# Token blocks 3 to 7 projected inside the attention, over one shared PSUM bank

### What does this kernel compute?

```python
x = x + _L0_attn_ref(_layernorm(x, axis=-1), ...)
...
q = (x @ Wq.T).reshape(bsz, seqlen, H, HD).transpose(0, 2, 1, 3)      # 16 heads of 16
k = (x @ Wk.T)...                                                     # 4 heads
v = (x @ Wv.T)...
v_g = jax.nn.sigmoid((x @ Wg.T)...)
v = v * v_g
q, k = _rms_norm(q), _rms_norm(k)
q, k = _apply_rotary(q, cos, sin), _apply_rotary(k, cos, sin)
q = q * q_gain.astype(q.dtype)[None, :, None, None]
...
a1 = _causal_attn(q1, k1, v1, scale, mask)      # q, k split in halves of 8
a2 = _causal_attn(q2, k2, v2, scale, mask)
y = jnp.concatenate([a1 - lp * a2, a1 + lp * a2], axis=-1)
return y @ Wo.T
```

### Which lines change?

`project` handles blocks 0 to 2 only, and the rows of the first two steps are loaded after block 0 instead of block 1. Blocks 3, 4, 5, 6 and 7 are cut into nine pieces of TensorE work each (two groups of four transposes, four projections of 128 tokens, three groups of four transposes), placed at fixed units of the attention: they begin in steps 8, 10, 12, 14 and 24 and end in the step after. Accumulation uses one bank; the other (SPARE) is used by turns and pieces, one after the other. VectorE copies the pieces out of it. The inverse roots of layernorm and RMS norm are computed on VectorE by a shift and three Newton steps instead of ScalarE's Sqrt, the sigmoid from ScalarE's Exp; ScalarE's other copies and its squares go to VectorE. GpSimd computes one half of the rotation and issues the stores of q and k. In VectorE's program copy_out and normalise stand ahead of the cut of the diagonal.

```diff
+PRE = 3
...
-                    if b == 0 and j == 1:
-                        sp.wait_ge(parts_out, 16 + 2 * OUT_DMAS * 16)
+                    if j == 0:
+                        sp.wait_ge(parts_out, 16 + OUT_DMAS * 16)
                         for n in range(2):
                             load_rows(sp, rows, q_parts, k_parts, n, rows_in)
-            sp.wait_ge(parts_out, 16 + BLOCKS * OUT_DMAS * 16)
+            sp.wait_ge(parts_out, 16 + PRE * OUT_DMAS * 16)
...
-        ACC = 2 * S_BUFS
+        ACC, SPARE = 2 * S_BUFS, 2 * S_BUFS + 1
...
+        FIRST_STEPS = {PRE + x: n for x, n in enumerate((8, 10, 12, 14, 24))}
+        at_unit = {("turn", n): last[n] + TURN for n in range(len(STEPS))}
+        for i, n in FIRST_STEPS.items():
+            at_unit |= {("x", i, c): first[n] + 6 + 2 * c for c in range(DC)}
+            at_unit |= {("qkvg", i, t): first[n] + 11 + 3 * t for t in range(BT)}
+            at_unit |= {("f", i, g): first[n + 1] + 11 + 2 * g for g in range(3)}
+        uses = sorted(at_unit, key=lambda use: at_unit[use])
+        place = {use: x for x, use in enumerate(uses)}
+        late = sorted(FIRST_STEPS)
...
                 sp.wait_ge(s_rdy, PAIRS * first[n - 1])
+                if b * BPB + J in late:
+                    sp.wait_ge(b_out, (late.index(b * BPB + J) + 1) * OUT_DMAS * 16)
                 load_rows(sp, rows, q_parts, k_parts, n, rows_in)
+                for i in late:
+                    if FIRST_STEPS[i] == n:
+                        if i > PRE:
+                            sp.wait_ge(spare_rdy, place["x", i - 1, 0] + 1)
+                        sp.dma_start(p_x, x_dram[:, i * BT:(i + 1) * BT, :]).then_inc(b_x_in, 16)
+            sp.wait_ge(b_out, len(late) * OUT_DMAS * 16)
...
+        @block.gpsimd
+        def _(pool):
+            pool.wait_ge(b_const_in, 16 * B_CONSTS)
+            for x, i in enumerate(late):
+                pool.wait_ge(b_qn, x + 1)
+                heads = "p t (h d) -> p t h d"
+                qn, rb = p_qn.rearrange(heads, d=HD), p_rb.rearrange(heads, d=HD)
+                for h, o in ((0, 1), (1, 0)):
+                    done = nc.gpsimd.tensor_tensor(
+                        rb[:, :, :, h * HALF:(h + 1) * HALF], qn[:, :, :, o * HALF:(o + 1) * HALF],
+                        p_rot[:, i * BT:(i + 1) * BT, None, HD + h * HALF:HD + (h + 1) * HALF]
+                        .to_broadcast([P, BT, NORMED, HALF]), ALU.mult)
+                done.then_inc(b_rb, 1)
+                b, tok = i // BPB, slice(i % BPB * BLK, (i % BPB + 1) * BLK)
+                for c in range(2):
+                    pool.wait_ge(b_lo, x * 3 + c + 1)
+                    for slot, part in enumerate(Q_SLOTS):
+                        nc.gpsimd.dma_start(q_parts[b, c * 16:(c + 1) * 16, slot, :, tok],
+                                            p_outq[:, part, c, :].bitcast(F32)).then_inc(b_out, 16)
+                pool.wait_ge(b_lo, x * 3 + 3)
+                for slot, part in enumerate(K_SLOTS):
+                    nc.gpsimd.dma_start(k_parts[b, :, slot, :, tok], p_outk[:, part].bitcast(F32)).then_inc(b_out, 16)
...
+                    for x, i in enumerate(late):
+                        if t == first[FIRST_STEPS[i] + 1] + 2:
+                            act.wait_ge(b_raw, (x + 1) * BT)
+                            nc.scalar.activation(p_sg, p_raw[:, :, QK + KV:COLS], ACT.Exp,
+                                                 scale=-1.0).then_inc(b_exp, 1)
...
-                nc.vector.tensor_copy(outT[:], psum[:, ACC + n % 2, :]).then_inc(ot_rdy, 1)
+                nc.vector.tensor_copy(outT[:], psum[:, ACC, :]).then_inc(ot_rdy, 1)
...
+            def rsqrt(x, y, spare):
+                bits = y.bitcast(mybir.dt.int32)
+                then(nc.vector.tensor_scalar(bits, x.bitcast(mybir.dt.int32), 1, None, ALU.logical_shift_right))
+                then(nc.vector.tensor_scalar(bits, bits, -1, 0x5F3759DF, ALU.mult, ALU.add))
+                for _ in range(3):
+                    then(nc.vector.tensor_tensor(spare, y, y, ALU.mult))
+                    then(nc.vector.scalar_tensor_tensor(out=spare, in0=spare, scalar=-0.5, in1=x, op0=ALU.mult,
+                                                        op1=ALU.mult))
+                    then(nc.vector.scalar_tensor_tensor(out=y, in0=spare, scalar=1.5, in1=y, op0=ALU.add,
+                                                        op1=ALU.mult))
+            def project_block(x, i, v, u):
+                heads = "p t (h d) -> p t h d"
+                if v == 2:
+                    dve.wait_ge(b_x_in, 16 * (x + 1))
+                    for t in range(BT):
+                        done = nc.vector.bn_stats(p_stats[:, t, :], p_x[:, t, :])
+                    then(done)
+                if v == 3:
+                    for t in range(BT):
+                        done = nc.vector.bn_aggr(p_mv[:, t, :], p_stats[:, t, :])
+                    then(done)
+                    then(nc.vector.tensor_scalar(p_var, p_mv[:, :, 1], LN_EPS, None, ALU.add))
+                    rsqrt(p_var, p_rstd, p_half[:, 0:BT])
+                if v == 5:
+                    for t in range(BT):
+                        done = nc.vector.tensor_scalar(p_xn[:, t, :], p_x[:, t, :], p_mv[:, t, 0:1], p_rstd[:, t:t + 1],
+                                                       ALU.subtract, ALU.mult)
+                    then(done)
+                for c in range(DC):
+                    if v == 7 + 2 * c:
+                        dve.wait_ge(spare_rdy, place["x", i, c] + 1)
+                        nc.vector.tensor_copy(p_xnT[:, c, :], psum[:, SPARE, :]).then_inc(spare_used, 1)
+                for t in range(BT):
+                    if v == 12 + 3 * t:
+                        dve.wait_ge(spare_rdy, place["qkvg", i, t] + 1)
+                        nc.vector.tensor_copy(p_raw[:, t, :], psum[:, SPARE, 0:COLS]).then_inc(spare_used, 1)
+                        dve.wait_ge(spare_used, place["qkvg", i, t] + 1)
+                        dve.sem_inc(b_raw, 1)
+                raw, rr = p_raw[:, :, 0:QK], p_rr.rearrange("p (t h) -> p t h", h=NORMED)
+                if u == 2:
+                    then(nc.vector.tensor_tensor(p_ra, raw, raw, ALU.mult))
+                if u == 3:
+                    then(nc.vector.tensor_reduce(p_ss, p_ra.rearrange("p t (h d) -> p (t h) d", d=HD), AX.X, ALU.add))
+                    then(nc.vector.tensor_scalar(p_ss, p_ss, 1.0 / HD, RMS_EPS, ALU.mult, ALU.add))
+                if u == 5:
+                    rsqrt(p_ss, p_rr, p_half)
+                if u == 6:
+                    if not x:
+                        dve.wait_ge(b_const_in, 16 * B_CONSTS)
+                    then(nc.vector.tensor_tensor(rr[:, :, 0:HEADS], rr[:, :, 0:HEADS],
+                                                 p_gain[:, None, :].to_broadcast([P, BT, HEADS]), ALU.mult))
+                    nc.vector.tensor_tensor(p_qn.rearrange(heads, d=HD), raw.rearrange(heads, d=HD),
+                                            rr[:, :, :, None].to_broadcast([P, BT, NORMED, HD]),
+                                            ALU.mult).then_inc(b_qn, 1)
+                if u == 7:
+                    dve.wait_ge(b_qn, x + 1)
+                    then(nc.vector.tensor_tensor(
+                        p_ra.rearrange(heads, d=HD), p_qn.rearrange(heads, d=HD),
+                        p_rot[:, i * BT:(i + 1) * BT, None, 0:HD].to_broadcast([P, BT, NORMED, HD]), ALU.mult))
+                if u == 10:
+                    dve.wait_ge(b_rb, x + 1)
+                    then(nc.vector.tensor_tensor(p_f, p_ra, p_rb, ALU.add))
+                if u == 11:
+                    dve.wait_ge(b_exp, x + 1)
+                    then(nc.vector.tensor_scalar(p_sg, p_sg, 1.0, 3e38, ALU.add, ALU.min))
+                    then(nc.vector.reciprocal(p_sg.rearrange("p t n -> p (t n)"), p_sg.rearrange("p t n -> p (t n)")))
+                for g in range(3):
+                    if u == 12 + 2 * g:
+                        if x:
+                            dve.wait_ge(b_out, x * OUT_DMAS * 16)
+                        bank = psum[0:P if g < 2 else KV, SPARE, :]
+                        hi, lo = (p_outq[:, part, g, :] if g < 2 else p_outk[:, part, :] for part in range(PARTS))
+                        dve.wait_ge(spare_rdy, place["f", i, g] + 1)
+                        then(nc.vector.tensor_copy(hi, bank))
+                        nc.vector.tensor_tensor(lo, bank, hi.bitcast(F32), ALU.subtract).then_inc(spare_used, 1)
+                        dve.wait_ge(spare_used, place["f", i, g] + 1)
+                        dve.sem_inc(b_lo, 1)
+                if u == 13:
+                    for t in range(BT):
+                        at = (i * BT + t) * KV_HEADS * VC2
+                        done = nc.vector.tensor_tensor(
+                            V[:, at:at + KV_HEADS * VC2].rearrange("p (n c) -> p n c", c=VC)[:, :, 0:HALF],
```

(123 more changed lines are left out.)

### Where does the old version spend its time?

The page is one execution under the profiler, slowest core; times in us unless marked ns, Lnnn a source line. Parts: engine busy times, 40 slices in busy tenths (PEclk is TensorE's granted clock), DMA queues, the critical chain, the costliest instruction groups (busy, mean ns, idle before and its releaser), DMA issues. The chain is left out here.

```text
span 1583.9 us, 27285 instructions
## 1 busy us (share of the span) xinstructions
PE 1244.9 (79%) x9888; PEld 549.7 (35%) x9888; DVE 609.1 (38%) x1580; ACT 1225.3 (77%) x1476; POOL 180.3 (11%) x176
## 2 busy tenths in 40 slices
PE   4555388888888888888888888888884937999997
PEld 2333132222222222232222222222223827888654
DVE  4766273322221211155332222112112679566376
ACT  1433399999999999999999999999992610788411
POOL 3112000000000000000000000000000000555475
PEclk9977599999999999999999999999996955899999
DMA  4454342222232330023142233023007320455544
GB/s 138 136 182 146 127 128 70 65 54 54 57 75 57 67 67 2 27 77 106 59 107 54 54 67 67 19 49 67 1 13 256 106 89 1 142 159 157 113 141 143
DMA packets 78743, 138.65 MB, mean 88 GB/s; under 512 B 19888, under 2 KB 43952, under 8 KB 76464
## 3 DMA queue, kind: packets, MB, share of 16 engines
q1 hardware_dynamic: 65168, 112.91, 24.9%
q0 software_dynamic: 8064, 23.08, 5.5%
q10 hardware_dynamic: 5408, 1.26, 0.4%
HBM read 97.35 MB, written 39.85 MB: 87 GB/s over the span
## 5 line engine op out<-in xcount | busy, mean ns | idle before, releaser
L522 ACT ACTIVATE a_probs<-psum 128x1024 f32<-128x1024 f32 x1088 | 999.2, 1130 | 2.6 <-PE psum L655 2.4
L680 PE MATMUL psum<-a_probs,V 128*32 128x512 f32 (+3 forms) x5120 | 582.0, 540 | 2.9 <-DVE a_probs L564 2.6
L564 DVE TENSOR_TENSOR a_probs<-a_probs,a_cap 128x256 f32<-128x256 f32 x512 | 198.9, 423 | 645.0 <-ACT a_probs L522 643.4
L655 PE MATMUL psum<-q_rows,k_rows 32*128 32x512 f32 (+3 forms) x2560 | 276.8, 447 | 179.7 <-ACT a_probs L522 163.4
L655 PEld LDWEIGHTS psum<-q_rows,k_rows 32*128 32x128 f32 x2560 | 116.7, 184 | 600.1 <-ACT a_probs L522 541.7
L680 PEld LDWEIGHTS psum<-a_probs,V 128*32 128x32 f32 x5120 | 111.8, 108 | 156.5 <-issue 136.3
L773 POOL DMA_DIRECT2D xn_rows<-f_xn x8 | 6.3, 784 | 1111.5 <-DVE f_xn L860 1111.5
L1216 ACT COPY work<-W 128x770 f32 x80 | 66.7, 834 | 81.7 <-DVEq L1244 62.8
L1299 PE MATMUL psum<-e_xsT,work 128*128 128x128 f32 x640 | 89.3, 284 | 0.2 <-issue 0.2
L1206 POOL DMA_INDIRECT work<-xn_rows,token x80 | 75.4, 942 | 119.2 <-POOLq L939 64.9
L1299 PEld LDWEIGHTS psum<-e_xsT,work 128*128 128x128 f32 x640 | 79.3, 195 | 4.5 <-issue 1.8
(11 more groups left out here) (144 smaller groups left out, 977.5 us busy)
## 6 DMA issues: line engine op xcount, KB each, us to landing
q_parts<-p_outq SPq DMA_DIRECT2D x64, 256.0 KB
q_rows<-q_parts SPq DMA_DIRECT2D x256, 64.0 KB, 2.5
k_rows<-k_parts SPq DMA_DIRECT2D x64, 256.0 KB, 5.0
k_rows<-k_parts SPq DMA_DIRECT2D x64, 192.0 KB, 3.7
sorted_y<-work SPq DMA_DIRECT2D x80, 128.0 KB
k_rows<-k_parts SPq DMA_DIRECT2D x64, 128.0 KB, 2.4
W<-experts SPq DMA_DIRECT2D x1, 6930.0 KB, 21.3
Y<-x SPq DMA_DIRECT2D x8, 512.0 KB, 3.8
```

Source lines behind the costliest of these rows:

```text
L522: nc.scalar.activation(probs[:, u % P_BUFS], psum[:, s * 2:s * 2 + 2, :], ACT.Exp, scale=SCALE).then_inc(exp_rdy, 1)
L564: done = nc.vector.tensor_tensor(square, square, cap[:, None, :].to_broadcast([P, 2, P]), ALU.min)
L655: done = nc.tensor.matmul(out[:, at:at + BLK - lo], k_rows[TILE_ROWS[head], i * P:(i + 1) * P], q_rows[TILE_ROWS[head], lo:BLK], start=(at ...
L680: done = nc.tensor.matmul(psum[head * VC:(head + 1) * VC, ACC + n % 2, lo:BLK], V4[:, b * QT + i, k, V_AT[h]:V_AT[h] + VC], probs[:, u % P ...
```

### What were the times without the change?

| | |
|---|---|
| time, median of 3 runs | 1585.42 us (1584.77 to 1589.81) |
| profiled execution, its own time | 1585.77 us |
| its span | 1583.9 us |
| TensorE matmul busy in the span | 1244.9 us (79%) |
| ScalarE busy | 1225.3 us (77%) |
| VectorE busy | 609.1 us (38%) |
| GpSimd busy | 180.3 us (11%) |
| first exponential of the attention | 186.37 us after the start |

### What was predicted before the run?

No engine was taken as near full before the attention, and ScalarE as the bound in it. 1585.4 - 91 (five blocks) + 2 (exponentials) + 10 (TensorE) + 2 (single bank) = 1508 us, range 1495 to 1523.

### Did it help?

The kernel now needs 2.8% less time.

The kernel takes 1542.51 us (median, 1540.01 to 1547.98) against 1585.89 us before; the ratio is 0.9724 [0.9704, 0.9744]. It is 43 us faster, where 77 were forecast.

The account below looks back on a forecast made before the run.

Parts of the forecast that it names:

- Five block periods: Stage before the attention: five of eight blocks leave it, at 18.2 us each, 91 us in all.
- the stage's start and its end stay: Stage before the attention: its start and its end (last split, stores, change of stage) stay as they were.
- the work of TensorE beside the exponentials: Attention: TensorE is 4.4 us short per block, 22 us for five; buffering absorbs about half, so 10 us.
- The 10.7 us of TensorE work in a block: Attention: a block's products and transposes bring TensorE 10.7 us, 6.6 us within 15 units and 4.1 within 5.
- VectorE has room: Attention: VectorE, busy for 262.8 of 1006 us, has room for the copies, Newton steps and squares; no time added.
- ScalarE's added exponentials: Attention: ScalarE gets one 128x256 exponential for each block, 0.386 us, 2 us in all.
- The change to one accumulation bank: Attention: a step's first product waits for a 0.685 us copy; TensorE fills that with scores; 2 us over 31 steps.
- The rival: Attention: in-order VectorE stops ScalarE 2 us at 45 pieces, 1 us at 31 bank changes; 1617 us; chance of slower 0.04.

### Why was the prediction wrong?

The prediction had the direction and the source of the gain, and overstated the gain: 1508 us, at most 1523, against 1542.5.

The main cause of the speed-up is the shorter stage before the attention: the first exponential comes at 110.8 us instead of 186.4. Five block periods were forecast at 91 us; the last projection starts at 59.7 us instead of 147.7, and the first at 19.4 instead of 16.2, so five periods did go, 88.0 + 3.2 = 91.2 us. But the first exponential comes only 75.6 us earlier. **The step that failed first is that the stage's start and its end stay: they grew by 15.6 us.** From the last projection's start to the first exponential it is 51.1 us instead of 38.7 (12.4 more): the change puts the 32 row loads of the first two steps ahead of the stores of block 1; issuing these loads takes the sync engine 14.8 us, and with two blocks left the stores behind them end the stage. With half of the loads moved to the attention's start the first exponential came 9.8 us earlier and the kernel took 1532.7 us; from the last projection's start it was then 41.4 us. The other 3.2 us are the later start; with the three loads of x each waiting for the one before, the first projection started 1.2 to 1.6 us earlier, and the rest of that term stays open.

**The other step that failed is the work of TensorE beside the exponentials, taken at 10 us because the spare time of the units that hold a block's pieces was added up and half of what was short counted as buffered.** The attention took 30.2 us longer, of which the whole sum allowed 14. With the projections cut from 448 to 16 columns and all else in place the kernel took 1521.1 us and the attention lost 20.5 us less: that is the largest cost. A 128x448 product holds TensorE for 0.95 us; scores and values take 1.44 us of a unit of 1.82, so a unit with a product is 2.38 us, and the spare 0.38 us of a unit without one is lost, since TensorE can run ahead of ScalarE only as far as the three pairs of PSUM banks for scores allow. This buffer is worth 0.14 us: of the two successive units with a product the first takes 2.24, the second 2.38, and the third, without one, 1.82. So 128 tokens cost 6.44 - 3 x 1.82 = 0.98 us, and 20 such groups 19.6. The 10.7 us of TensorE work in a block came out near the truth by luck, as two wrong sizes cancelled: a block's 8 products leave 16 records (x128 for eight blocks), so 8 x 0.54 = 4.3 us should have been 8 x 0.95 = 7.6; the transposes, counted at 6.4 us by their mean durations, overlap, and a group of four takes only 0.59 us, 2.9 us for a block's five.

That VectorE has room, for which the sum had no term, held by its share and failed in its order: the attention lost 7.3 us less when VectorE's steps for the projected block were put ahead of the cuts of the diagonal (1536.1 us, one run). ScalarE's added exponentials, forecast at 2 us, took 2.3. The change to one accumulation bank, forecast at 2 us, cost under 1 us in the 22 steps without pieces. The time of the products and the order of the cuts together answer for 27.8 of the 30.2 us, if they add; they were not run together. A run that halved each product and gave each half a unit of its own, which would have tested the rule of the single unit directly, also moved other work and took 1569.5 us; in the one step that it left undisturbed otherwise it gave back 1.1 us of an expected 3, as a unit with a half still takes 2.01.

The rival, that VectorE's order would stop ScalarE at every piece and make the kernel slower, named a wait that is there, at 7.3 us instead of the 121 that it put on it.

### What carries over to other kernels?

Work hidden beside a bound engine must fit each turn of the pipeline, not the sum of the spare time: compare the length of one piece with what one turn spares, and give buffers only what their depth can hold. When a serial stage is shortened, look again at what it hid; loads that had six blocks to sink into stood on the path when two were left. And an in-order engine with a low busy share can still delay: place its long work away from the operations that others wait for.

### What did the runs show of the hardware?

Halving a product's columns does not halve its time. At a granted clock of 1.00 a float32 product with 448 columns holds TensorE for 0.95 us, one with 224 for 0.58, and one with 16 for 0.33 where the next work followed at once. So the first 224 columns fewer save 0.37 us and the next 208 only 0.25, and a piece made narrower gives back less than its share. (The Trainium skill, "FP8 and Floating Point Precision", section "TensorE Precision Notes", says that true float32 goes through the array in four passes. An estimate from that, with one clock for a column in each pass and 2.4 GHz, the level at which a granted clock of 1.00 stands here, is 224 x 4 / 2.4 = 373 ns, and the 0.37 us between 448 and 224 columns agree; for the next 208 columns it would be 347 ns, and 0.25 us was measured.)
